# Row maxima from three part products, two tiles at a time in two half-height rows of strips

**Trace summary.** The page is one execution under the profiler, slowest core; times in us unless marked ns, Lnnn a source line. Parts: engine busy times, 40 slices in busy tenths (PEclk is TensorE's granted clock), DMA queues, the critical chain, the costliest instruction groups (busy, mean ns, idle before and its releaser), DMA issues. The chain is left out here.

```text
span 6337.9 us, 169186 instructions
## 1 busy us (share of the span) xinstructions
PE 5662.7 (89%) x63492; PEld 3385.3 (53%) x63492; DVE 4182.0 (66%) x6934; ACT 2696.5 (43%) x5424; POOL 1260.9 (20%) x681
## 2 busy tenths in 40 slices
PE   7599999999995986999999999969888989688789
PEld 3245555555553652555555555446554555466655
DVE  5688898888853236888898888332345622899822
ACT  1047776777771221676776777702221111000011
POOL 1497900000000111000000000001221000677700
PEclk9789999999997996899999999979999999777799
DMA  5412201001003133101001010031101110100010
GB/s 175 139 50 79 76 29 33 25 27 33 19 6 121 33 102 102 31 19 33 29 22 33 19 33 19 5 113 37 37 13 58 37 48 27 35 20 20 10 45 27
DMA packets 216611, 288.34 MB, mean 45 GB/s; under 512 B 17186, under 2 KB 188196, under 8 KB 207140
## 3 DMA queue, kind: packets, MB, share of 16 engines
q1 hardware_dynamic: 198180, 246.14, 12.5%
q0 software_dynamic: 4064, 25.18, 1.2%
q10 hardware_dynamic: 13600, 6.56, 0.4%
HBM read 183.19 MB, written 94.11 MB: 44 GB/s over the span
## 5 line engine op out<-in xcount | busy, mean ns | idle before, releaser
L357 DVE TENSOR_REDUCE a_piece_max<-a_first_ps 128x1 f32<-128x512 f32 (+3 forms) x4608 | 2643.4, 639 | 490.1 <-PE a_first_ps L240 457.4
L329 ACT ACTIVATE a_exps<-a_second_ps 128x512 f32<-128x512 f32 (+3 forms) x4608 | 2242.3, 566 | 1109.5 <-PE a_second_ps L240 1105.8
L240 PE MATMUL a_first_ps<-a_k_rows,a_q_rows 96*32 96x512 bf16 (+3 forms) x18432 | 2063.2, 379 | 140.4 <-DMA a_v_cols<-v_cols 99.0
L240 PE MATMUL a_second_ps<-a_q_rows,a_k_rows 98*32 98x512 bf16 (+3 forms) x18432 | 1893.9, 365 | 36.1 <-ACT a_exps L329 26.4
L276 PE MATMUL a_acc_ps<-a_exps,a_v_cols 128*32 128x512 f32 (+3 forms) x9216 | 1244.9, 561 | 1.5 <-issue 1.0
L240 PEld LDWEIGHTS a_first_ps<-a_k_rows,a_q_rows 96*32 96x32 bf16 x18432 | 683.0, 96 | 783.3 <-DVE a_piece_max L357 401.2
L240 PEld LDWEIGHTS a_second_ps<-a_q_rows,a_k_rows 98*32 98x32 bf16 x18432 | 735.0, 97 | 597.6 <-ACT a_exps L329 272.7
L894 POOL MEMSET m_spread<- 16x256 f32 x2 | 0.6, 302 | 2814.4 <-POOLq L1966 2814.4
L1040 PE MATMUL f_up_ps<-f_xt,f_wi 128*128 128x512 f32 x896 | 408.5, 599 | 6.6 <-DMA f_bias_out<-in_L_ffn_down_bias_dram 6.6
L276 PEld LDWEIGHTS a_acc_ps<-a_exps,a_v_cols 128*32 128x32 f32 x9216 | 357.5, 110 | 97.4 <-ACT a_exps L329 4.5
L1051 PE MATMUL f_y_ps<-f_wd,f_act_t 128*128 128x256 f32 x1792 | 392.1, 379 | 0.0
(11 more groups left out here) (216 smaller groups left out, 5471.8 us busy)
## 6 DMA issues: line engine op xcount, KB each, us to landing
v_cols<-p_v_tiles SPq DMA_DIRECT2D x16, 1024.0 KB, 6.9
a_v_cols<-v_cols SPq DMA_DIRECT2D x32, 512.0 KB
f_raw<-x SPq DMA_DIRECT2D x32, 512.0 KB, 4.6
q_parts<-p_parts SPq DMA_DIRECT2D x32, 384.0 KB, 2.7
k_parts<-p_parts SPq DMA_DIRECT2D x32, 384.0 KB, 2.7
a_q_rows<-q_parts SPq DMA_DIRECT2D x32, 384.0 KB
a_k_rows<-k_parts SPq DMA_DIRECT2D x32, 384.0 KB
x<-f_y SPq DMA_DIRECT2D x24, 512.0 KB, 3.2
```

What stands on the lines that cost most here:

```text
L240: done = pe.matmul(out[c:c + 32], left[:, c:c + 32], right, start=start, stop=stop, tile_position=(0, c))
L329: nc.scalar.activation(exps[:, t % NE, start:BANK], second_ps[:, t % NS, start:BANK], ACT.Exp, scale=HD ** -0.5).then_inc(exp_ready, 1)
L357: nc.vector.reduce_max(piece_max[:, qt, piece:piece + 1], first_ps[:, j % FS, 0:width], AX.X).then_inc(first_read, 1)
```

**Old kernel.**

| What | Value |
|---|---|
| time, median of 3 runs | 6342.14 us (6329.34 to 6342.16) |
| time of the profiled execution | 6339.66 us |
| span of the profiled execution | 6337.9 us |
| busy over the span | PE 5662.7, DVE 4182.0, ACT 2696.5, POOL 1260.9 us |
| row maxima on DVE (L357) | 4608 instructions, 2643.4 us |
| exponentials on ACT (L329) | 4608 instructions, 2242.3 us |
| first-pass scores on PE (L240, a_first_ps) | 18432 instructions, 2063.2 us, mean 379 ns of one |
| second-pass scores on PE (L240, a_second_ps) | 18432 instructions, 1893.9 us |
| products with v on PE (L276) | 9216 instructions, 1244.9 us |

**Computes.**

```python
x = x + _L0_attn_a_ref(_layernorm(x), W_qkv, W_o)       # causal softmax attention, rotary, S = 4096
x = x + _L0_ffn_ref(_layernorm(x), ...)
x = x + _L0_attn_b_ref(_layernorm(x), W_Q, W_K, W_V, W_O)   # causal softmax attention, S = 4096
...
    # both attentions, for each head:
    scores = jnp.einsum('bhqd,bhkd->bhqk', Q, K) / jnp.sqrt(jnp.float32(d_k))     # d_k = 16
    scores = jnp.where(causal, scores, -jnp.inf)
    attn = jax.nn.softmax(scores, axis=-1)
    out = jnp.einsum('bhqk,bhkd->bhqd', attn, V)
```

**Change tried.** The first pass uses three of the six part products, 48 rows of contraction. Two jobs of it form a pair: one uses rows 0 to 47 of q_rows and k_rows at row 0 of the array, the other rows 64 to 111 of q_upper and k_upper at row 64, so that their eight matmuls lie in eight different tiles of the array and in two PSUM banks. The causal masks of a pair come behind both. Four banks instead of three hold first-pass scores; the sums with v have one bank instead of two, so ScalarE copies each of the first four strips out after its last tile, and TensorE waits for that copy before it begins the strip that follows in the same partitions. Pairs are spread over 92% of the half rounds. VectorE waits once for each pair. A head is loaded with 13 DMAs instead of 7, with 18 instead of 12 blocks of 16 rows for queries and keys; the second pass still uses all six part products.

```diff
     ident_bf, ident_f, mask_first, mask_second = consts
     jobs = first_pass_jobs()
     rounds = second_pass_rounds()
     J = len(jobs) + 1
+    PAIRED = len(jobs) // 2
     R, T = len(rounds), 4 * len(rounds)
 
-    work = [sum(job[2] for job in jobs[:j + 1]) for j in range(len(jobs))]
-    job_end = [sum(w <= work[-1] * min(1.0, (g + 1) / R / 0.88) for w in work) for g in range(R)]
-    FS, NS, NE = 3, 3, 8
-    COPIES = (max(i for i, tiles in enumerate(rounds) if any(t[1] < 4 for t in tiles)), R - 1)
-    LOADED = 7 * DMA
+    work = [sum(job[2] for job in jobs[:2 * j + 2]) for j in range(PAIRED)]
+    pair_end = [sum(w <= work[-1] * min(1.0, (g + 1) / (2 * R) / 0.92) for w in work) for g in range(2 * R)]
+    FS, NS, NE = 4, 3, 8
+    FIRST_END = [4 * p + 3 for p in range(4)]
+    READS = 5
+    LOADED = 13 * DMA
 
     with ExitStack() as ctx:
         def sb(name, shape, dt):
@@ -149,6 +149,8 @@
 
         q_rows = sb("q_rows", [P, 3, S], BF16)
         k_rows = sb("k_rows", [P, 3, S], BF16)
+        q_upper = sb("q_upper", [P, 3, S], BF16)
+        k_upper = sb("k_upper", [P, 3, S], BF16)
         v_cols = sb("v_cols", [P, 3, TILES, VW], F32)
         exps = sb("exps", [P, NE, BANK], F32)
         out_t = sb("out_t", [P, 2, BANK], F32)
@@ -158,12 +160,13 @@
         shift_lo = sb("shift_lo", [TILES, P], BF16)
         first_ps = ps("first_ps", [P, FS, BANK])
         second_ps = ps("second_ps", [P, NS, BANK])
-        acc_ps = ps("acc_ps", [P, 2, BANK])
+        acc_ps = ps("acc_ps", [P, BANK])
 
         loaded = [sem(f"{tag}_loaded{i}") for i in range(3)]
         constants_set = sem(f"{tag}_constants_set")
         first_ready = sem(f"{tag}_first_ready")
         first_read = sem(f"{tag}_first_read")
+        pairs_begun = sem(f"{tag}_pairs_begun")
         max_ready = sem(f"{tag}_max_ready")
         hi_ready = sem(f"{tag}_hi_ready")
         shift_stored = sem(f"{tag}_shift_stored")
@@ -179,11 +182,18 @@
         def _(sp):
             def load(h):
                 q, k, n, full = q_rows[:, h.slot, :], k_rows[:, h.slot, :], h.index, loaded[h.slot]
-                sp.dma_start(q[0:3 * HD], q_parts[n]).then_inc(full, DMA)
-                sp.dma_start(k[0:3 * HD], k_parts[n][0].partition_broadcast(3)).then_inc(full, DMA)
-                sp.dma_start(q[3 * HD:5 * HD], q_parts[n][0:2]).then_inc(full, DMA)
-                sp.dma_start(k[3 * HD:5 * HD], k_parts[n][1].partition_broadcast(2)).then_inc(full, DMA)
+                qu, ku = q_upper[:, h.slot, :], k_upper[:, h.slot, :]
+                sp.dma_start(q[0:2 * HD], q_parts[n][0:2]).then_inc(full, DMA)
+                sp.dma_start(k[0:2 * HD], k_parts[n][0].partition_broadcast(2)).then_inc(full, DMA)
+                sp.dma_start(q[2 * HD:3 * HD], q_parts[n][0]).then_inc(full, DMA)
+                sp.dma_start(k[2 * HD:4 * HD], k_parts[n][1].partition_broadcast(2)).then_inc(full, DMA)
+                sp.dma_start(qu[64:64 + 2 * HD], q_parts[n][0:2]).then_inc(full, DMA)
+                sp.dma_start(ku[64:64 + 2 * HD], k_parts[n][0].partition_broadcast(2)).then_inc(full, DMA)
+                sp.dma_start(qu[64 + 2 * HD:64 + 3 * HD], q_parts[n][0]).then_inc(full, DMA)
+                sp.dma_start(ku[64 + 2 * HD:64 + 3 * HD], k_parts[n][1]).then_inc(full, DMA)
+                sp.dma_start(q[3 * HD:5 * HD], q_parts[n][1:3]).then_inc(full, DMA)
                 sp.dma_start(q[5 * HD:6 * HD], q_parts[n][0]).then_inc(full, DMA)
+                sp.dma_start(k[4 * HD:5 * HD], k_parts[n][0]).then_inc(full, DMA)
                 sp.dma_start(k[5 * HD:6 * HD], k_parts[n][2]).then_inc(full, DMA)
                 sp.dma_start(v_cols[:, h.slot], v_cols_dram[n]).then_inc(full, DMA)
 
@@ -194,7 +204,7 @@
                                  part[:, :]).then_inc(shift_stored, DMA)
 
             def store_out(h, s):
-                sp.wait_ge(acc_read, h.at(2, s + 3))
+                sp.wait_ge(acc_read, h.at(READS, 1 + (READS if s else READS - 1)))
                 for c in range(4):
                     q0, row = (4 * s + c) * BANK, 32 * (3 - c if s else c)
                     sp.dma_start(heads_out[h.index][:, q0:q0 + BANK],
@@ -209,8 +219,7 @@
                     store_shift(h.next(1))
                 store_out(h, 1)
 
-            sp.sem_inc(acc_read, 2)
-            begin_at_one(sp, first_read, shift_stored, *out_stored)
+            begin_at_one(sp, acc_read, first_read, shift_stored, *out_stored)
             load(Head(0, 0))
             load(Head(0, 1))
             store_shift(Head(0, 0))
@@ -234,22 +243,29 @@
 
         @block.tensor
         def _(pe):
-            def by_quarters(out, left, right, start, stop):
+            def by_quarters(out, left, right, start, stop, row=0):
 
                 for c in range(0, P, 32):
-                    done = pe.matmul(out[c:c + 32], left[:, c:c + 32], right, start=start, stop=stop, tile_position=(0, c))
+                    done = pe.matmul(out[c:c + 32], left[:, c:c + 32], right, start=start, stop=stop, tile_position=(row, c))
                 return done
 
-            def first_job(h, j):
-                qt, k0, width, diagonal, _ = jobs[j]
-                pe.wait_ge(first_read, h.past(J, max(0, j - FS + 1)))
-                done = by_quarters(first_ps[:, j % FS, 0:width], q_rows[0:ROWS, h.slot, qt * P:(qt + 1) * P],
-                                   k_rows[0:ROWS, h.slot, k0:k0 + width], start=True, stop=diagonal is None)
-                if diagonal is not None:
-                    done = by_quarters(first_ps[:, j % FS, diagonal:diagonal + P], ident_bf[:, :], mask_first[:, :],
-                                       start=False, stop=True)
-                done.then_inc(first_ready, 1)
+            def first_pair(h, i):
+                pe.wait_ge(first_read, h.past(J, max(0, 2 * i + 1 - FS + 1)))
+                pe.sem_inc(pairs_begun, 1)
+                for upper in range(2):
+                    j = 2 * i + upper
+                    qt, k0, width, diagonal, _ = jobs[j]
+                    q, k, row = ((q_rows, k_rows, 0), (q_upper, k_upper, 64))[upper]
+                    done = by_quarters(first_ps[:, j % FS, 0:width], q[row:row + 3 * HD, h.slot, qt * P:(qt + 1) * P],
+                                       k[row:row + 3 * HD, h.slot, k0:k0 + width], start=True, stop=diagonal is None, row=row)
+                    if diagonal is None:
+                        done.then_inc(first_ready, 1)
+                for j in (2 * i, 2 * i + 1):
+                    diagonal = jobs[j][3]
+                    if diagonal is not None:
+                        by_quarters(first_ps[:, j % FS, diagonal:diagonal + P], ident_bf[:, :], mask_first[:, :],
+                                    start=False, stop=True).then_inc(first_ready, 1)
 
             def turn_maxima(h):
                 pe.wait_ge(max_ready, h.at(1, 1))
@@ -269,11 +285,13 @@
 
             def times_v(h, g):
 
+                if g == 0:
+                    pe.wait_ge(acc_read, h.at(READS, 1))
+                elif g - 1 in FIRST_END:
+                    pe.wait_ge(acc_read, h.at(READS, 2 + FIRST_END.index(g - 1)))
                 for p, (kt, c, start, _) in enumerate(rounds[g]):
-                    if kt == 0 and c in (0, S // BANK - 1):
-                        pe.wait_ge(acc_read, h.at(2, 1 + c // 4))
                     pe.wait_ge(exp_ready, h.at(T, NS + 4 * g + p + 1))
-                    pe.matmul(acc_ps[32 * p:32 * p + VW, c // 4, start:BANK], v_cols[:, h.slot, kt, :],
+                    pe.matmul(acc_ps[32 * p:32 * p + VW, start:BANK], v_cols[:, h.slot, kt, :],
                               exps[:, (4 * g + p) % NE, start:BANK], start=kt == 0, stop=kt == 4 * c + 3,
                               tile_position=(0, 32 * p)).then_inc(pv_done, 1)
 
@@ -283,38 +301,36 @@
                 for t in range(4):
                     scores(h, t)
 
-            def job_if_due(h, j, due):
-                if due:
-                    first_job(h, j)
-                return j + due
+            def pairs_due(h, i, due):
+                for n in range(i, due):
+                    first_pair(h, n)
+                return max(i, due)
 
             def step(h, last):
 
-                n, j = h.next(1), len(jobs) + 1 if last else 0
+                n, i = h.next(1), PAIRED + 1 if last else 0
                 if not last:
                     pe.wait_ge(loaded[n.slot], n.filled(LOADED))
                 for g in range(R):
-                    if j == len(jobs):
+                    if i == PAIRED:
                         turn_maxima(n)
-                        j += 1
+                        i += 1
                     if g + 1 == R and not last:
                         pe.wait_ge(shift_stored, n.past(2 * DMA, 2 * DMA))
                     m, t0 = (h, 4 * g + 4) if g + 1 < R else (n, 0)
-                    for i in range(4):
-                        j = job_if_due(n, j, j < job_end[g])
-                        if i == 2:
```

(41 more changed lines are left out.)

**Forecast.** TensorE was taken as the limit, VectorE as the next bound after pairing; 4 us a head saved over 30 heads (120 us), less 15 us for each attention's load, gave about 90 us saved: 6250 us, range 6100 to 6430.

**After the run.** Run time went up by 5.4%.

| | before | after |
|---|---|---|
| time, median | 6342.15 us (6329.34 to 6342.18) | 6682.5 us (6666.72 to 6687.54) |
| ratio | | 1.0538, 95% interval 1.0516 to 1.056 |
| span of the profiled execution | 6337.9 us | 6685.8 us |

A forecast was written before the change was run, and what follows sets the result against it.

The forecast's parts named there:

- The bound: In an attention head, TensorE would need 83 us and VectorE 88 us; the head was taken as 93 us.
- The halved products: In a head's first pass, 144 jobs cost 28 us; run in pairs side by side they cost 14 us.
- the change of height: Between full-height and half-height use of the array: 144 changes a head, from 52 ns, 7 us or somewhat more.
- The head's end: At a head's end VectorE needs some 8 us more for last maximum, turn, split, store and last round.
- Copies and loads: Waits for strip copies add perhaps 2 us a head; larger first loads add 15 us for each of two attentions.
- The rival on the other side: If each height change empties the array 0.17 us, TensorE needs 107 us a head, kernel about 6670 us (slower: 0.30).

**Why the prediction was wrong.**

The forecast was 6250 us, faster, with a range to 6430; measured were 6682.5 us, 5.4% slower (ratio 1.0538, interval 1.0516 to 1.056). The main cause is that first-pass jobs are handled in pairs. With six part products at full height, so that nothing runs in half-height rows, and the jobs ending at 88% of a head, the kernel took 6400.98 us with single jobs and 6672.63 us with pairs: 272 us, beside 340 us for the whole change. This is shown with full-height products; no run had single jobs at half height, or single jobs spread over 92% of a head. The rest of the sum, run by run: 58 us for one bank for the sums, the single copies and the larger loads; -28 us for pairs that end at 92% instead of 88%, at full height; +38 us for half height with three part products.

- **The bound was taken from averages.** The prediction said that TensorE would need 83 us a head and VectorE 88 us, and set the head at 93. It asked whether VectorE could take all jobs in a head, not whether they reach it evenly, and put the waits of the two engines for each other at nothing. This is the step that failed. TensorE runs in program order and a pair is two jobs for VectorE, 1.2 us. With two pairs a round TensorE sets the pace (2.62 us a round, with 2.4 us of maxima), and with a third it stands until VectorE has freed banks: at full height such a round lasted 3.82 us on the timeline. Single jobs bring four or five a round, mostly 2.6 to 2.9 us. Going to pairs cost 8 us for fewer places (not clear of noise), 94 us for jobs that come due two at once, and 170 us when both engines wait for both banks. VectorE's idle time before maxima in the whole kernel rose from 490.1 to 812.5 us while its work stayed at 2650 us. The Trainium skill, TensorEngine Tiling (Array Packing), PSUM Bottleneck, says that tiling makes TensorE faster but not the reading of PSUM. The trace agrees: over 400 us amid the first attention one maximum took 640 ns before and 638 after.
- **The halved products gave nothing.** The step that two jobs side by side cost half was right as far as it went: on the timeline they start 0.01 us apart. The term of the sum that was mis-sized is the change of height, put at 52 ns from a one-row matmul: each takes 0.11 to 0.12 us, so the 144 of a head come to some 16 us (an estimate), not 7. The two of a pair cost what the halving gives, 0.45 us with them against 0.43 us for two full-height jobs. In the runs, half height was 18 us (at 88%) to 38 us (at 92%) slower than full height by pairs. The Trainium skill, TensorEngine Tiling (Array Packing), Key Properties, says that "Changing tiling mode (not just tile) drains the TensorE"; the 0.11 us on either side of a pair agree.
- **The head's end was put at some 8 us in VectorE's bound, with no wait of TensorE for it.** TensorE stood there 1.15 us for the last maximum and 2.33 us for its store, and the granted clock fell to a mean of 0.69 in that 10 us window, where it had stayed at 1.00. The last two rounds of a head and the first of the next took 13.2 us in place of 8.7, part of it for a third pair in that first round. With the pairs ending at 88% these rounds took 9.7 us, and the clock stayed at 1.00 there, but the kernel took 6690.7 us: eight rounds of a head then held a third pair instead of five, and TensorE stood 1.85 us for the last maximum instead of 1.15.
- **Copies and loads** were put at 2 us a head and 15 us for each of the two first loads, 90 us in all; with single full-height jobs the one bank, the copies and the larger loads cost 58 us. The loads were somewhat too high: 65.7 instead of 57.3 us in the first attention, and VectorE's wait ahead of the second went from 35.37 to 47.14 us. The copies' 2 us a head were about right. Waits for the copies themselves are small, 1.6 us in 400 us, but the fourth exponential of a round comes behind a copy on ScalarE, and the four rounds of a head where this happens took 12.3 us in place of 10.4.
- **The rival on the other side** named about 6670 us, from 0.17 us for each change of height. The time is near, the mechanism isn't: the change of height measures 0.11 us, and taking it away with the whole of half height gives back 38 us.

The long rounds are there in the changed kernel too. With the columns of each maximum halved, rounds with a third pair fell from 3.7 to 3.1 to 3.2 us and the kernel to 6535.56 us. What the waits by pairs cost at half height stays open. With them taken away where it could be done, the kernel took 6671.6 us (ratio 1.0537, interval 1.052 to 1.0555), the same within the intervals; but in 36% of the pairs the second job then started 0.1 us or more behind the first, in three quarters of these with its bank long free, so that the added waits most likely cost time of their own. Of the 10 us that a head lost in the changed kernel, the traces put 3.6 us in four of the five rounds with a third pair, 4.5 us in the head's end with the fifth, and 1.9 us in the rounds behind copies; no run takes these apart.

**What to carry to other kernels.**

When two engines are both near their limit, cost a new unit of work by what the second engine needs for one of it and by the banks between them, round by round; averages over a head hide that the engine in program order stands whenever a unit too many comes due. Packing two small matmuls into half-height rows gained nothing here: with full-height work between, the two changes of 0.11 us cost what the one quartet of 0.21 us that is saved was worth. By these figures it would pay if several pairs shared one change of height, which no run tried. When the faster part of a pipeline ends later in its turn, follow the way back of its last result to the first user, stand of TensorE and clock included.

**What the runs showed of the hardware.**

Two jobs at rows 0 and 64 of the array, eight matmuls of 48 rows, start 0.01 us apart and take 0.40 us each, about what a full-height quartet takes (0.39 to 0.40 us). A change between full and half height costs 0.11 to 0.12 us, twice what a one-row matmul between taller ones had suggested. After TensorE had stood 1.15 and 2.33 us within 4 us, a product with v that takes 0.89 us at the full clock took 1.70 us (1148.91 to the next matmul at 1150.61); the granted clock of that 10 us window was 0.69 in the mean, so part of it lay at the lower of the two levels, 1.2 GHz.
